# Row maxima of attention as three bfloat16 terms, turned by matmuls with three weight columns

**Trace summary.** How to read it: one execution, slowest core, us unless ns; L and a number is a source line. 1 busy time by engine, 2 the same in 40 slices (tenths; PEclk the granted TensorE clock), 3 DMA queues, 4 the chain that set the end, 5 groups by cost and what they waited for, 6 DMA issues and landing times. The chain is left out here.

```text
span 1045.9 us, 28694 instructions
## 1 busy us (share of the span) xinstructions
PE 963.1 (92%) x9287; PEld 810.4 (77%) x9288; DVE 670.8 (64%) x1802; ACT 539.2 (52%) x1058; POOL 255.8 (24%) x299
## 2 busy tenths in 40 slices
PE   1999789999999999999988879999999999999996
PEld 1888667777777777777766869988989889898895
DVE  4223677888888888888894635555655556555563
ACT  1223587878887888887875032423324233232331
POOL 3000000122222222212123502323323233232333
PEclk9899699999999999999996889999999999999999
DMA  4122012223322223222222522321323213232220
GB/s 86 54 67 67 30 52 65 66 84 92 87 76 84 79 90 90 84 82 76 74 76 83 163 89 43 57 36 32 61 41 57 46 34 56 41 57 44 41 43 1
DMA packets 71332, 67.69 MB, mean 65 GB/s; under 512 B 20924, under 2 KB 62838, under 8 KB 71158
## 3 DMA queue, kind: packets, MB, share of 16 engines
q1 hardware_dynamic: 51286, 48.97, 16.9%
q0 software_dynamic: 19424, 16.99, 9.3%
q10 hardware_dynamic: 576, 1.11, 0.3%
HBM read 38.98 MB, written 29.89 MB: 66 GB/s over the span
## 5 line engine op out<-in xcount | busy, mean ns | idle before, releaser
L1515 ACT ACTIVATE hg<-ps,b1s 128x256 f32<-128x256 f32 x312 | 122.4, 475 | 275.9 <-PE ps L1660 275.9
L1660 PE MATMUL ps<-xs,ws 128*128 128x256 bf16 x1872 | 210.6, 273 | 0.3 <-issue 0.3
L1675 PE MATMUL ps<-ws,hs 128*128 x1872 | 210.6, 273 | 0.0
L1660 PEld LDWEIGHTS ps<-xs,ws 128*128 x1872 | 183.1, 98 | 21.7 <-issue 0.5
L1675 PEld LDWEIGHTS ps<-ws,hs 128*128 128x128 bf16 x1872 | 183.2, 98 | 20.8
L1620 POOL DMA_INDIRECT out<-yt,target x78 | 126.5, 1621 | 51.1 <-issue 51.1
L816 POOL TENSOR_TENSOR rstd<-var_e,minus_half 125x2 f32<-125x2 f32 x33 | 25.7, 778 | 441.6 <-DVE var_e L926 441.6
L666 ACT ACTIVATE p<-ps 125x752 f32<-125x752 f32 x128 | 102.1, 798 | 18.9 <-PE ps L1189 17.3
L1559 DVE CAST hs<-hg 128x1024 bf16<-128x1024 f32 x78 | 54.2, 694 | 83.9 <-ACT hg L1515 83.9
L1561 DVE TENSOR_TENSOR hs<-hg,hs 128x1024 bf16<-128x1024 f32 x78 | 95.6, 1226 | 2.7
L682 ACT ACTIVATE qs<-ps 2x500 fp32r<-2x500 f32 x128 | 74.2, 579 | 32.4 <-PE ps L1221 30.6
(11 more groups left out here) (207 smaller groups left out, 1624.5 us busy)
## 6 DMA issues: line engine op xcount, KB each, us to landing
wraw<-in_L_ffn_w SPq DMA_DIRECT2D x128, 128.0 KB
tile_in<-rows SPq DMA_DIRECT2D x39, 272.0 KB, 3.0
h_ln<-acc SPq DMA_DIRECT2D x17, 250.0 KB
acc<-ws SPq DMA_DIRECT2D x16, 250.0 KB
h_new<-acc SPq DMA_DIRECT2D x16, 250.0 KB
out<-h_new SPq DMA_DIRECT2D x16, 250.0 KB
rows<-p SPq DMA_DIRECT2D x5, 272.0 KB
out<-yt,target POOLq DMA_INDIRECT x78
```

What stands on the lines that cost most here:

```text
L1515: ins = act.activation(hg[u][:, j, :], hidden(j), ACT.Gelu, bias=b1s[:, bass.ds(e, 1), j])
L1660: mm = pe.matmul(hidden(j), w, xs[u][:, c, xp, :], start=n == 0, stop=n == 3 * DC - 1)
L1675: mm = pe.matmul(ps[:, BY + u, t * D:(t + 1) * D], hs[u][:, j, hp, t * 128:(t + 1) * 128], w, start=j == 0 and hp == 0 and wp == 0, stop=j ...
```

**Old kernel.**

| | before |
|---|---|
| median of three runs | 1046.97 us (1045.48 to 1047.6) |
| profiled execution, its own time | 1047.64 us |
| profiled execution, span | 1045.9 us |
| TensorE matmul busy | 963.1 us, 92% |
| VectorE busy | 670.8 us, 64% |
| ScalarE busy | 539.2 us, 52% |
| first and last start of the turn of the maxima | 107.0 and 562.2 us |

**Computes.**

```python
Q = (c_q @ W_uq).reshape(Bx, Sx, N_HEADS, D_K)
K = (c_kv @ W_uk).reshape(Bx, Sx, N_HEADS, D_K)
scores = jnp.einsum('bqhd,bkhd->bhqk', Q, K) / math.sqrt(D_K)
scores = jnp.where(causal, scores, -jnp.inf)
attn = jax.nn.softmax(scores, axis=-1)
out = jnp.einsum('bhqk,bkhd->bqhd', attn, V).reshape(Bx, Sx, N_HEADS * D_K)
```

**Patch.** VectorE makes three bfloat16 terms of each negated maximum, one after the other, where it made two terms in 32-bit words. The turn of the maxima, four transposes of 128 columns each by a 32-bit identity, becomes eight bfloat16 matmuls with three weight columns, whose results go to partitions 32 to 34 and 96 to 98. ScalarE copies three rows for two, and the rows of ones in the key operand become three. A memset of the old wide tile goes.

```diff
-        mxt = sb("mxt", [TT, 2 * LOW + 8], F32)
-        max_cells = mxt[:, 0:2 * LOW].rearrange("p (a c) -> p a c", a=2)[:, :, MAXROW:MAXROW + 8].rearrange(
-            "p a (t r w) -> p t r a w", t=2, r=2)
+        max_cells = sb("mxt", [TT, 8, 4], BF16)
+        max_rest = sb("max_rest", [TT, 8], F32)
...
-                pool.memset(mxt[:, :], 0.0)
...
-                    dve.memset(crow[:, 1, o + MAXROW:o + MAXROW + 2], 1.0)
-                    dve.memset(crow[:, 3, o + MAXROW:o + MAXROW + 2], 1.0)
+                    dve.memset(crow[:, 1, o + MAXROW:o + MAXROW + 3], 1.0)
+                    dve.memset(crow[:, 3, o + MAXROW:o + MAXROW + 3], 1.0)
...
-                        row = slice(a * LOW + MAXROW, a * LOW + MAXROW + 2)
+                        row = slice(a * LOW + MAXROW, a * LOW + MAXROW + 3)
...
-                    m4 = mx[:, :, :].rearrange("p t (r a) -> p t r a", a=2)
-                    dve.tensor_scalar(max_cells[:, :, :, :, 0].bitcast(F32R), m4, -1.0, None, ALU.mult)
-                    dve.drain()
-                    dve.scalar_tensor_tensor(out=max_cells[:, :, :, :, 1].bitcast(F32R), in0=m4, scalar=-1.0,
-                                             in1=max_cells[:, :, :, :, 0], op0=ALU.mult,
-                                             op1=ALU.subtract).then_inc(max_rows, 1)
+                    m = mx[:, :, :].rearrange("p t r -> p (t r)")
+                    dve.tensor_scalar(max_cells[:, :, 0], m, -1.0, None, ALU.mult)
+                    dve.drain()
+                    dve.scalar_tensor_tensor(out=max_rest[:, :], in0=m, scalar=-1.0, in1=max_cells[:, :, 0],
+                                             op0=ALU.mult, op1=ALU.subtract)
+                    dve.drain()
+                    dve.tensor_copy(max_cells[:, :, 1], max_rest[:, :])
+                    dve.drain()
+                    dve.tensor_tensor(max_cells[:, :, 2], max_rest[:, :], max_cells[:, :, 1], ALU.subtract
+                                      ).then_inc(max_rows, 1)
...
                     for r in range(2):
                         for t in range(2):
-                            mm = pe.transpose(ps[:, BQ, r * S + t * TT:r * S + (t + 1) * TT],
-                                              mxt[:, 4 * t + 2 * r:4 * t + 2 * r + 2 * LOW], ident[0:TT, 0:TT])
+                            for a in range(2):
+                                row = a * LOW + MAXROW
+                                mm = pe.matmul(ps[row:row + 3, BQ, r * S + t * TT:r * S + (t + 1) * TT],
+                                               max_cells[:, 4 * t + 2 * r + a, 0:3], identb[0:TT, 0:TT],
+                                               start=True, stop=True, skip_group_check=True)
```

**After the run.** The kernel now needs 2.8% more time.

The changed kernel took 1076.73 us in the median of four runs (1074.09 to 1078.11), against 1047.28 us for the kernel before on the same chip: a ratio of 1.0281, 95% interval 1.0254 to 1.0307. The profiled execution took 1077.9 us, with a span of 1076.1 us.

The account below looks back on a forecast made before the run. The prediction took VectorE to set the pace in attention. To 1047 us it added 27 us for VectorE's added operations net of its short waits, with the expert stage untouched: 1074 us, 8 times in 10 between 1062 and 1081.

Parts of the forecast that it names:

- VectorE, not TensorE, paces the loop: Attention: VectorE, busy 103.94 of 120 us with few waits, sets the pace; TensorE's greater busy time is overlapped.
- the opposite case: Attention: TensorE's stream paces, VectorE's waits swallow the operations; 0.3 us saved per step, 1027 us; chance of faster 0.09.
- Each added operation costs about 0.26 us, start to start: Maxima's terms on VectorE: two more eight-column operations, each behind a drain, add about 0.52 us per step, 33 us over 64.
- The long wait per sequence is no slack: First step of a sequence: statistics follow the maxima's terms, so VectorE's long wait (4.3 us in the stretch) moves along.
- The short waits absorb about 0.1 us per step: Attention: only VectorE's waits for weight casts and a few others absorb; about 0.42 us per step, 27 us, stays.
- The saved TensorE time is simply worth nothing: Turn of the maxima: eight small matmuls take perhaps half of the transposes' 0.65 us, but shorten no wait of VectorE.

**Why the prediction was right, and the step it left out.**

The forecast was 1074 us, from 1062 to 1081; the median is 1076.73.

The main cause of the slowdown is VectorE's two added operations per step. VectorE sets the pace of the attention loop, and nearly all of their time went onto the path: with these two operations alone, beside the old transposes, the kernel took 1074.51 us against 1048.69 for the kernel before, 25.8 us more, where the changed kernel lost 29.5. Both figures hold some stretches at TensorE's lower clock. Taken by sequences of four steps at the full granted clock, 28.55 us became 30.44 with the operations alone and 30.40 with the whole change.

- *VectorE, not TensorE, paces the loop.* Right in the main. TensorE's busy time of 111.67 in 120 us was largely overlap: the shorter turn alone, at the full clock, took a sequence from 28.55 to 28.23 us, a quarter of the 1.2 us that the opposite case needed. Not all of it was: five dummy matmuls ahead of each turn, about 1.5 us a sequence, lengthened that 28.23 to 28.85 us.
- *Each added operation costs about 0.26 us, start to start, though it works on eight columns.* Right: the four now start at 419.63, 419.89, 420.13 and 420.38 us. The Trainium skill, VectorE: DVE Perf Modes, section "The TRN2 errata", has a formula for one float32 addition that is nearly all fixed part, (N + 151)/0.96 ns; for N = 8 an estimate by it is 166 ns, and the trace shows 0.17 to 0.18 us for these operations, about as it says, before the drain is counted. Its section "Rules for kernel authors" advises to lower the count of operations rather than of semaphores; this trace agrees as to the count, with 128 more instructions and 20.7 us more busy time; no run here varied the semaphores.
- *The long wait per sequence is no slack, because it hangs on statistics that VectorE makes after the terms.* Right, and undersized. With the two operations only in the first of the four steps, the one that holds this wait, a sequence lengthened by 0.76 us, not by 0.52. GpSimd's multiplication takes 0.45 instead of 0.20 us because it now starts inside VectorE's weight split, and the chain to the wait's end carries that too. The kernel before shows the same in one sequence: with that multiplication at 0.71 us inside the split, it took 29.07 us instead of 28.55. With the statistics moved ahead of the terms the four waits fell from 6.1 to 0.8 us and the time to 1069.59 us.
- *The short waits absorb about 0.1 us per step, 0.42 stay on the path.* Nearly right in size: at the full clock 0.46 us per step stayed (1.85 us by four), and 0.40 without the GpSimd term above. The waits for weight casts vanished (1.0 us in 120), and so did a wait of about the same size ahead of VectorE's split of the latents (0.9 us), which comes between the statistics and the weight split. The second was no free gain: it had kept the weight split clear of GpSimd's multiplication.
- *The saved TensorE time is simply worth nothing.* This is the step that failed. The prediction had no term for the granted clock. A shorter turn leaves TensorE idle for longer, and stretches at 1.2 GHz followed: the turn alone took 1060.95 us, 12.3 more than the kernel before, with a mean clock from 300 to 420 us of 0.94 where it had been 1.00, and five dummy matmuls per turn brought it back to 1053.34 us with the clock at 1.00. Part of the 12.3 us is GpSimd's late multiplication, which the weight split lengthened in eight of thirteen sequences there and in none with the dummies. By the 0.5 us that it cost in the kernel before, eight such sequences make an estimate of up to 4 us; the rest goes with the clock, and no run parts the two. In the changed kernel this costs less, by the difference between sequences with and without such stretches about 3 us of the 29.5. The two operations leave TensorE idle as well: with the old transposes kept, the mean clock was 0.97 too. So the shares do not add, and a run that filled TensorE's idle time in the changed kernel did not hold the clock; the 3 us are read from one trace, not isolated by a run. The Trainium skill, TensorE: Matmul & The Clock Gate, section "What's actually happening", says that the gate follows how busy the array has been lately; the trace agrees, with matmuls 0.21 us apart after an idle time of 0.87 us, and 0.12 us apart elsewhere. One idle time does not settle it, as 1.07 us of idling in the changed kernel left the clock as it was; why some of these waits were followed by a slow stretch and others not stays open.

The range held because the two omissions are small. Over the thirteen sequences compared, 0.42 us per step makes 21.8 us, and the kernels differ by 27.1: about 20.8 for VectorE's operations net of its waits, 3.3 for GpSimd's longer multiplication, and about 3 for the clock.

**What to carry to other kernels.**

On an engine that sets the pace, count instructions and drains, not elements: two operations on eight columns cost 0.5 us a step here. Before a wait is called slack, follow what it waits for back to its start; if that is the waiting engine itself, the wait moves with it. And a saving on an engine that is off the path is not always free of effect: on TensorE it made the kernel 12 us slower when done alone, so read the granted clock by stretches, and compare equal loop rounds at equal clock.

**What the runs showed of the hardware.**

Less TensorE work made the loop slower, and added dummy work made it faster (1060.95 and 1053.34 us): with less to do, mean granted clock from 300 to 420 us fell from 1.00 to 0.94, and single rounds of the loop rose from 28.2 to as much as 31.1 us, of which up to about 0.5 us can be GpSimd's, as told next.

A GpSimd multiplication of two columns took 0.20 us where it started at least 0.03 us ahead of VectorE's weight split, 0.71 us where it started 0.04 us into it, and 0.45 us where it started 0.29 us into it: in both late cases it ended 0.05 to 0.06 us after the split's 0.69 us were over. The Trainium skill, SBUF — State Buffer, section "SBUF: two separate sides", has an exclusive lock between GpSimd and a VectorE operation with two SBUF inputs, which the weight split is; the trace agrees, with 0.45 and 0.71 for 0.20 us.
